# Four graph layers on one core: another order of transposes, weighted sums and scores in the attention rounds

## The edit

Heads 1 and 5 are transposed into `BANK_PROJ` instead of `BANK_PT`, directly behind heads 0 and 4. Each weighted sum stands behind these two transposes and directly in front of a burst of scores; the transposes of the reciprocals and of x move behind the burst. VectorE copies heads 1, 4, 5 and 7 and ScalarE heads 0, 2, 3 and 6, and both have their steps reordered. Waits are added for `BANK_PROJ`.

```diff
-DVE_COPIES, ACT_COPIES = (0, 2, 4, 5), (1, 3, 6, 7)
+DVE_COPIES, ACT_COPIES = (1, 4, 5, 7), (0, 2, 3, 6)
...
-                    return BANK_X if g.is_number(B - 1) and h in (3, 5, 7) else BANK_PT
+                    if g.is_number(B - 1) and h in (3, 5, 7):
+                        return BANK_X
+                    return BANK_PROJ if h in (1, 5) else BANK_PT
...
                 def k(g, ot):
                     if ot == 0:
                         wait(pe, S["y_summed"], g.count(1, -2))
+                        if g.has(-1):
+                            pe.wait_ge(*self.copied(g + -1, 1))
...
                 def transpose_probs(g, h):
...
+                    elif h == 1:
+                        pe.wait_ge(S["k_ready"], g.count(1, 1))
+                        wait(pe, S["y_summed"], g.count(1, -1))
+                    elif h == 5:
+                        pe.wait_ge(S["k_ready"], g.count(1, 2))
+                    elif h in (2, 6):
+                        pe.wait_ge(*self.copied(g, h - 2))
                     elif h:
                         pe.wait_ge(*self.copied(g, h - 1))
...
                 def pv(g, ot):
...
-                    pe.wait_ge(*self.copied(g, DVE_COPIES[2 * ot + 1]))
-                    pe.wait_ge(*self.copied(g, ACT_COPIES[2 * ot + 1]))
+                    for copies in (DVE_COPIES, ACT_COPIES):
+                        pe.wait_ge(*self.copied(g, max(h for h in copies if h // HG == ot)))
...
                 def project_out(g, nt):
                     if nt == 0:
...
+                        if g.has(1):
+                            pe.wait_ge(*self.copied(g + 1, 5))
...
             # TensorE's step
                         transpose_probs(g, 0)
...
+                    if now:
+                        transpose_probs(g, 1)
                     if before:
                         pv(g + -1, 1)
                     if now:
-                        transpose_probs(g, 1)
+                        scores(g, 1)
+                        transpose_probs(g, 2)
                     if before:
                         transpose_recip(g + -1)
-                    if now:
-                        scores(g, 1)
-                        transpose_probs(g, 2)
                     if after:
                         k(g + 1, 0)
                         k(g + 1, 1)
...
                         transpose_probs(g, 4)
+                        transpose_probs(g, 5)
                         pv(g, 0)
-                        transpose_probs(g, 5)
-                    if g.is_number(-1):
+                    if after:
                         scores(g + 1, 0)
                     if g.has(2):
...
                         self.pe_transpose_x(pe, g + 2)
-                    if after and not g.is_number(-1):
-                        scores(g + 1, 0)
                     if now:
                         transpose_probs(g, 6)
```

More of the change, by code:

```diff
@@ L1130, in step @@
                         exps(g, 0)
-                    if before and not g.is_number(B):
-                        act_copy(g + -1, 7)
-                    if now:
                         exps(g, 1)
@@ L1140, in step @@
                         exps(g, 2)
+                        act_copy(g, 0)
                     if g.is_number(0):
@@ L1143, in step @@
                     if now:
-                        act_copy(g, 1)
+                        exps(g, 3)
+                        act_copy(g, 2)
                     if before:
@@ L1147, in step @@
                     if now:
-                        exps(g, 3)
                         exps(g, 4)
+                        act_copy(g, 3)
+                        exps(g, 5)
                     if before:
                         o_high(g + -1)
-                    if now:
-                        act_copy(g, 3)
-                        exps(g, 5)
                     if after:
@@ L1158, in step @@
                         exps(g, 6)
+                        exps(g, 7)
                     if g.has(2):
@@ L1161, in step @@
                     if now:
-                        exps(g, 7)
                         act_copy(g, 6)
-                    if g.is_number(B - 1):
-                        act_copy(g, 7)
                 return step
@@ L1265, in step @@
                         y_sum(g + -2)
+                    if before:
+                        dve_copy(g + -1, 7)
                     if now:
                         masked_max(g, 2)
-                        dve_copy(g, 0)
                         masked_max(g, 3)
@@ L1273, in step @@
                     if now:
+                        dve_copy(g, 1)
                         masked_max(g, 4)
-                        dve_copy(g, 2)
-                    if before:
-                        normalize_o(g + -1)
+                        masked_max(g, 5)
+                        masked_max(g, 6)
                     if after:
@@ L1283, in step @@
                     if now:
-                        masked_max(g, 5)
-                        masked_max(g, 6)
+                        masked_max(g, 7)
+                    if before:
+                        normalize_o(g + -1)
+                    if now:
                         dve_copy(g, 4)
-                        masked_max(g, 7)
                         dve_copy(g, 5)
-                    if after and not g.is_number(-1):
-                        masked_max(g + 1, 0)
-                    if g.is_number(-1):
+                    if after:
                         masked_max(g + 1, 0)
@@ L1295, in step @@
                         self.dve_xt_low(dve, g + 2)
-                    if after and not g.is_number(-1):
-                        masked_max(g + 1, 1)
                     if now:
                         recip_sums(g)
+                    if g.is_number(B - 1):
+                        dve_copy(g, 7)
                 return step
```

## What the kernel has to compute

```python
q, k, v = (split_heads(h @ W.T + b) for ...)           # 8 heads of 32
scores = jnp.einsum('bhqd,bhkd->bhqk', q, k) * scale
scores = jnp.where(mask, -jnp.inf, scores)             # mask = (adj == 0)
attn = jax.nn.softmax(scores, axis=-1)
out = jnp.einsum('bhqk,bhkd->bhqd', attn, v)
out = out.transpose(0, 2, 1, 3).reshape(b, n, 256) @ Wo.T + bo
x = _layernorm(x + out)
```

## The kernel as it stood

| | us |
|---|---|
| time, median of 3 runs | 1288.82 (1285.42 to 1289.48) |
| the profiled execution, its own time | 1287.73 |
| its span in the profile | 1285.9 |
| granted TensorE clock, mean share of full speed | 0.994 |
| TensorE matmul busy | 1255.6 (98%) |
| ScalarE busy | 1053.1 (82%) |
| VectorE busy | 1040.7 (81%) |
| GpSimd busy | 835.5 (65%) |
| one steady round of layer 3, from one weighted sum of heads 4 to 7 (start 899.43) to the next (913.96) | 14.53 |

### Profiler output for the unedited kernel

The page is one execution under the profiler, slowest core; times in us unless marked ns, Lnnn a source line. Parts: engine busy times, 40 slices in busy tenths (PEclk is TensorE's granted clock), DMA queues, the critical chain, the costliest instruction groups (busy, mean ns, idle before and its releaser), DMA issues. The chain is left out here.

```text
span 1285.9 us, 42396 instructions
## 1 busy us (share of the span) xinstructions
PE 1255.6 (98%) x12747; PEld 1077.4 (84%) x12747; DVE 1040.7 (81%) x3748; ACT 1053.1 (82%) x3184; POOL 835.5 (65%) x1288
## 2 busy tenths in 40 slices
PE   8999999999999999999989999999999999999996
PEld 6888888888888888888778888888888888888885
DVE  4888877888888888888779999688888888888886
ACT  3544469999999999999858888799989999999995
POOL 2565546777767777777544444567677777777774
PEclk8999999999999999999999999999999999999999
DMA  5333320000110001100123222101100011001100
GB/s 168 108 107 114 107 75 34 35 35 33 41 41 33 33 33 41 41 33 27 43 91 115 112 108 93 49 27 43 43 33 33 33 41 41 33 33 41 39 21 34
DMA packets 50754, 71.95 MB, mean 56 GB/s; under 512 B 6000, under 2 KB 26096, under 8 KB 50672
## 3 DMA queue, kind: packets, MB, share of 16 engines
q1 hardware_dynamic: 50672, 70.93, 15.5%
HBM read 12.20 MB, written 8.39 MB: 16 GB/s over the span
## 5 line engine op out<-in xcount | busy, mean ns | idle before, releaser
L1103 ACT ACTIVATE probs<-probs,neg_max 128x256 f32<-128x256 f32 x1024 | 509.4, 501 | 40.2 <-DVE neg_max L1190 40.2
L1190 DVE CUSTOM_DVE_ANT_0 probs<-ps,mask 128x256 f32<-128x256 f32 x1024 | 385.1, 419 | 101.9 <-PE ps L944 96.6
L963 PE MATMUL ps<-ident,probs 128*128 128x128 f32 x2048 | 321.2, 280 | 7.5 <-ACT probs_t L1113 3.1
L963 PEld LDWEIGHTS ps<-ident,probs 128*128 128x128 f32 x2048 | 225.4, 140 | 79.0 <-DVE probs_t L1200 36.2
L1200 DVE COPY probs_t<-ps 128x512 f32<-128x512 f32 x256 | 176.7, 690 | 55.1 <-PE ps L963 55.0
L1103 ACT ACTIVATION_READ_ACCUMULATOR probs<-probs,neg_max 128x1 f32 x1024 | 195.5, 191 | 0.0
L1113 ACT ACTIVATE probs_t<-ps 128x512 f32<-128x512 f32 x256 | 151.9, 593 | 30.5 <-PE ps L963 30.2
L595 POOL TENSOR_SCALAR var_eps<-mean_var 128x2 f32<-128x2 f32 x126 | 24.1, 191 | 229.7 <-DVE mean_var L586 229.6
L608 POOL TENSOR_SCALAR y_out<-y_sb,mean_var,rstd 128x256 f32<-128x256 f32 x122 | 148.4, 1220 | 0.3 <-POOL rstd L600 0.2
L980 PE MATMUL ps<-probs_t,v_sb 128*32 128x256 f32 x2048 | 137.0, 385 | 1.8 <-ACT probs_t L1113 1.8
L844 POOL TENSOR_SCALAR recip_rep<-recip,defined 128x256 f32<-128x256 f32 x128 | 59.6, 476 | 73.7 <-DVE recip L1205 73.5
(11 more groups left out here) (190 smaller groups left out, 3753.7 us busy)
## 6 DMA issues: line engine op xcount, KB each, us to landing
x_res<-y_out SPq DMA_DIRECT2D x96, 256.0 KB, 2.3
x_in<-x_res SPq DMA_DIRECT2D x96, 256.0 KB, 2.3
x_in<-in_x SPq DMA_DIRECT2D x32, 256.0 KB, 2.8
out_y<-y_out SPq DMA_DIRECT2D x32, 256.0 KB, 2.1
x_res<-in_L_gnn_W SPq DMA_DIRECT2D x3, 256.0 KB, 3.2
x_res<-in_L_gnn_Wq SPq DMA_DIRECT2D x2, 256.0 KB, 4.2
x_res<-in_L_gnn_Wk SPq DMA_DIRECT2D x2, 256.0 KB, 4.8
x_res<-in_L_gnn_Wv SPq DMA_DIRECT2D x2, 256.0 KB, 5.1
```

What stands on the lines that cost most here:

```text
L963: last = nc.tensor.transpose(ps[:, bank, kt * N + qt * P:kt * N + (qt + 1) * P], probs[:, h, qt, kt * P:(kt + 1) * P], ident[:])
L1103: last = nc.scalar.activation(probs[:, h, qt, :], probs[:, h, qt, :], ACT.Exp, bias=neg_max[:, g.par, j:j + 1], scale=-1.0, accum_out=sums ...
L1190: last = nc.vector.tensor_tensor_reduce(probs[:, h, qt, :], ps[:, BANK_S + h % HG, qt * N:(qt + 1) * N], mask[:, qt, :], -SCALE, HIGHEST, ...
```

## On the chip

Change in run time: -1.2%.

| | before | after |
|---|---|---|
| time, median, us | 1288.69 (4 runs) | 1272.78 (1271.01 to 1273.51, 4 runs) |
| ratio to before | | 0.9876 (95% interval 0.9865 to 0.9888) |
| the profiled execution, its own time / its span, us | 1287.73 / 1285.9 | 1273.51 / 1271.7 |
| TensorE busy, us | 1255.6 (98%) | 1241.0 (98%) |
| one steady round, mean of 15 and 16 rounds of layer 3, us | 14.53 | 14.26 |

The kernel became 15.9 us faster. A round is 0.267 us shorter in layer 1 and in layer 3 alike. Each of the two layers has 29 such full rounds (the ones at its ends lack some groups), and 58 x 0.267 = 15.5 us, so the full rounds hold nearly all of it.

What follows compares the result with a forecast made beforehand. TensorE was taken to bound the 14.53 us round; two entries and two exits, 2 x (0.18 + 0.15) = 0.66 us, about half given back, left 0.3 us x 62 rounds = 19 us: 1270 us, between 1254 and 1291.

Steps and rivals of the forecast that it cites:

- TensorE is the limit, so a shorter sequence shortens the round: Steady attention round: TensorE busy all 200 us, so shortening its sequence shortens the 14.53 us round, until ScalarE's 13.3 us.
- 62 rounds: The number of rounds by which the predicted saving of 0.3 us per round was multiplied, giving 19 us.
- Entering tiles costs 0.18 us: Transposes before weighted sum or scores: hold TensorE 0.53 us, against 0.35 before full-array matmuls; two entries per round go.
- Leaving a weighted sum costs 0.15 us: Transposes behind a weighted sum: hold TensorE 0.50 us, 0.15 over the 0.35; two such exits per round go.
- Half of 0.66 us is given back by the switch from weighted sum to scores and by waits: Per round: of 0.66 us saved, half lost to the unpriced column-to-row tile switch and tighter waits, leaving 0.3 us.
- Every wait still ends a few tenths early: Heads 1 and 5 exponentiated earlier, k's split ending sooner before scores: every wait still ends a few tenths of a microsecond early.
- The way to the other side: ScalarE, its copies moved, waits 1.5 us per round for VectorE and TensorE; round 14.8 us, kernel 1305 us; slower 0.15.

## Review

### Why the prediction was right

The prediction was 1270 us, within 1254 to 1291, and faster with 0.74; measured were 1272.78 us after 1288.69. The main cause is the one it named: on a TensorE without gaps, a round goes from transposes into narrow tiles twice instead of four times, and each entry costs 0.17 us (four transposes hold TensorE 0.53 us in front of tiles and 0.36 in front of full-array matmuls). With only the reciprocals' transposes put back between weighted sum and scores, the gain is gone (1288.44 us): these transposes held TensorE 0.59 us instead of 0.36 and the ones behind the scores 0.41 instead of 0.49, 0.15 us per round, and most of the remainder is a wait of 0.08 us per round that the later scores bring. With the x transposes put back too, the boundaries alone add 0.27 us to a round of 14.26, which is the whole gain of 0.27. Both of these kernels also wait where the changed one does not, so what the boundaries cost is read from the groups' own times and not from the totals; no run undoes one boundary without bringing a wait.

**TensorE is the limit, so a shorter sequence shortens the round: right.** It was busy 200 of 200 us before and after, and 58 full rounds x 0.267 us = 15.5 us of the 15.9 measured. The prediction counted 62 rounds, some of which stand at the layers' ends and lack groups.

**Entering tiles costs 0.18 us: right.** The first weight load of each group of tiles behind transposes stood idle 0.17 us, in front of weighted sum and scores before, in front of the weighted sum alone after.

**Leaving a weighted sum costs 0.15 us: the step that was mis-sized.** It compared transposes with other transposes behind them (0.50 us) with transposes that have full-array matmuls behind them (0.35 us), and so put down to the weighted sum what belongs to the next neighbour. Being behind tiles adds only 0.05 to 0.06 us (0.41 beside 0.36 in front of full-array matmuls, 0.59 beside 0.53 in front of tiles). Having other transposes behind them adds 0.08 us: behind scores 0.49 beside 0.41, and the first of two heads in a row 0.44 (0.965 less the second's 0.53) beside 0.36. Transposes stood directly in front of other transposes at two places of a round and now do at four, which gives back 2 x 0.08 us.

**Half of 0.66 us is given back by the switch from weighted sum to scores and by waits: the size was nearly right, by luck.** The switch cost nothing that the trace shows (the weighted sum held TensorE 1.001 us after 1.002), and the one wait of TensorE found in a steady round, at head 5, cost 0.01 us. What was given back is the mis-sized exit and the new neighbours among transposes. By the measured terms, two entries of 0.17 and two exits of 0.055, less two boundaries between transposes of 0.08, 0.02 by which the projections grew and 0.01 of waiting, are 0.26 us, beside 0.27 measured. Why the output projection grew (1.497 to 1.526 us) is open.

**Every wait still ends a few tenths early: right for the scores, not for head 5.** The last part of k ended at 912.69 us in one round, the scores began at 913.06. But the transposes of head 5 began directly behind its exponentials, 0.05 us after they ended, in every one of 14 rounds, so nothing was left there; it cost only 0.014 us per round. With the scores a little later, in the kernel with the reciprocals' transposes put back, it cost 0.08. ScalarE does wait more than before, 0.75 us per round for q alone (10.5 us in 14 rounds), but TensorE's groups lose nothing by it that the trace shows. The way to the other side, a ScalarE that holds the round up, did not happen here; with ScalarE and VectorE left in their old orders and split of copies it did, and the kernel took 1395.16 us.

**The second bank for heads 1 and 5**, of which the prediction said nothing, brings no time by itself. With the bank and its waits alone the kernel took 1288.51 us beside 1288.57. It only allows two heads to be transposed without a copy between them.

### What to carry to other kernels

When an engine has no gaps, its time can still change with the order of its groups: measure each group from its start to the next one's start, by what stands before it and behind it, and compare only groups with the same neighbours on the other side. Let groups of narrow tiles follow each other, put full-array transposes on one side of them, and check what that does to the neighbours of the transposes. An order that suits one engine must be followed by the engines that feed it, since each takes its work in order and one early wait holds up all that stands behind it.

### What the runs showed of the hardware

The step from a weighted sum on column tiles to scores on row tiles cost nothing measurable (the weighted sum held TensorE 1.001 us in front of scores and 1.002 in front of transposes), while the step from full-array transposes to either cost 0.17 us: a direct run of two tilings was far cheaper here than a detour over the full array. Weight loads stood idle 0.41 us behind a weighted sum whatever followed, without TensorE's matmuls losing that time, so an idle weight load is no proof of a wait: with head 5's transposes in a bank of their own the step stayed 0.50 us. Four transposes behind full-array matmuls held TensorE 0.36, 0.44 or 0.53 us in front of full-array matmuls, of other transposes and of tiles, though each group does the same work.
